# A transformer block on one NeuronCore: x in two buffers, a low part over two banks, other loads first, and new orders on all engines

## The chip, the cores and the metric

The kernel runs on one core of one Trainium2 chip. The metric is the device time of one execution in microseconds; the time given for a kernel is the median of its runs.

## What is computed

There are B = 8 items of S = 512 tokens with D = 256 channels. Each item goes through linear attention with 16 heads and through a gated feed-forward layer, both modulated by a vector c (adaptive layer norm), in float32:

```python
mod = (_silu(L0_c) @ L0_wmod).reshape(L0_c.shape[0], 6, 1, -1)
sa, ca, ga, sb, cb, gb = (mod[:, 0], mod[:, 1], mod[:, 2], mod[:, 3], mod[:, 4], mod[:, 5])
ga = (2 * (ga >= 0) - 1) * jnp.maximum(jnp.abs(ga), 0.25)      # gb the same
h = _layernorm(x, axis=-1) * (1 + ca) + sa
x = x + ga * _L0_attn_ref(h, L0_attn_w_qkv, L0_attn_b_qkv, L0_attn_w_proj, L0_attn_b_proj)
h = _layernorm(x, axis=-1) * (1 + cb) + sb
x = x + gb * _L0_ffn_ref(h, L0_ffn_w_gate, L0_ffn_w_up, L0_ffn_w_down)

# attention: softmax of q over the 16 channels of a head, softmax of k over the tokens
kv = jnp.einsum('bhsd,bhse->bhde', k, v)
out = jnp.einsum('bhsd,bhde->bhse', q, kv)                     # then the projection w_proj

# feed-forward, inner width F = 704; fp4_linear rounds x and w, in blocks of 16, to a grid of 8 magnitudes
h = _silu(fp4_linear(x, w_gate)) * fp4_linear(x, w_up)
return fp4_linear(h, w_down)
```

## The kernel before

An item is four tiles of 128 tokens (T = 4), in two pairs; the channels are two groups of 128 (KC = 2); the inner width is padded to six chunks (FC = 6, of which FULL = 5 are whole, and the last has REST = 64 rows). The engines work by hand-written programs: every engine has one list of steps, in the order in which it runs them, and waits on semaphores for the steps of the others. An item's steps, with the engine that does each:

- `stats1` (VectorE), `variance_1` (ScalarE), `power1` (GpSimd), `norm_1` (ScalarE): the first layer norm, from `x_in`.
- `turn_input`, `keys`, `queries`, `turn_keys`, `keys_input`, `keys_values`, `fold_projection`, `turn_queries`, `attend` (TensorE): the attention. In between, `attention_low`, `k_max`, `q_bias`, `q_max`, `q_sum`, `kv_mask`, `m_scale` (VectorE), `attention_input`, `attention_high`, `k_exp`, `k_tokens`, `gram_scaled`, `q_exp`, `q_turned` (ScalarE) and `q_sub`, `q_norm` (GpSimd).
- `residual` (GpSimd, line 438): x_res = x_in + a row of `rep`, the modulation rows of the item spread over the partitions. `add_residual` (VectorE) adds it to the attention's result and gives x2.
- `stats2`, `norm_2`, `modulate`, `x_amaxes`, `x_scaled`, `x_round`, `x_dequant`, `turn_x`, `x_high`, `x_low`: the second layer norm and the rounding to the grid, for a pair of tiles at a time.
- `gate_up` (TensorE), tile by tile in three parts of 512, 512 and 384 columns; `gate_silu` (ScalarE), `h_up`, `h_amaxes`, `h_scales`, `h_round` (VectorE), `h_sixfold`, `h_magnitude` (ScalarE), `h_scaled`, `h_dequant` (GpSimd): the hidden values and their rounding.
- `turn_hidden(b, t, i)` (TensorE) turns chunks 0 to 3 into the first bank of `ps_t` (i = 0), chunks 4 and 5 into the second (i = 1); `h_turned` (ScalarE, L825) copies each half as the high part; `h_low` (VectorE, line 1328, L1332 and L1335) makes the low part of each half when that half is copied; `down` (TensorE, line 1946, L1952 to L1957) waits for the half that it comes to. `down_gate` (VectorE, L1343), `finish` (GpSimd) and `store` (SyncE) end the tile.

A product of float32 accuracy is made of three fp32r products, of high and low parts (`split_product`, L1838 to L1840, and `down`).

The feed-forward of one item runs beside the attention of the next and the first steps of the one after it. The loop `Fori(1, B - 4)` on every engine makes three trips; before it and after it the same steps are written out in an order of their own. SyncE issues all DMAs, in the order of its list: `next_x(a)` (line 299) waits until the residual of the item before has read `x_in` and until its norm is done; `next_rep` waits for the last readers of `rep`; `store(b, t)` waits for `finish`.

At the start, x of item 0, c, the first third of `w_mod`, `w_qkv`, the gate/up weights in three pieces (`load_gate_up`), the rest of `w_mod` and the other weights are loaded. TensorE first turns the identity 40 times (`keep_busy`, L1998; two records each), then computes the modulation (`mod_columns`, L2005; `mod_rows`, L2028). The weights are transposed on TensorE into four PSUM banks (`turn_weight`, `w_high`, `w_low`), and those of the feed-forward are rounded to the grid first: `w_amaxes` (L1356), `w_scales`, `w_scaled`, `w_magnitude`, `w_round`, `w_dequant`. The magnitudes of the three gate/up pieces lie in PSUM, in the banks of `ps_gu`. GpSimd makes the gates of the modulation rows (`modulation_gates`), VectorE completes `rows` (`projected_rows`, L1416), and SyncE stores them to DRAM, from where `next_rep` and `next_gb` read the rows of an item back into all partitions.

## Time and profile before

| | us |
|---|---|
| median of 3 runs | 435.54 (433.99 to 435.98) |
| profiled execution, its own time | 435.15 |
| its span, from the first to the last instruction | 433.3 |
| busy: TensorE (matmul) | 398.2 (92%) |
| VectorE | 357.7 (83%) |
| ScalarE | 261.8 (60%) |
| GpSimd | 272.3 (63%) |
| mean granted clock of TensorE | 0.98 |

Times in the rows are microseconds from the start of the span, or nanoseconds where a mean of one instruction is given. PE is TensorE, PEld its weight loads, DVE VectorE, ACT ScalarE, POOL GpSimd, SP SyncE. In a row of the windows each engine has its busy time and, in brackets, its number of instructions; then come the granted clock of TensorE (1.00 is 2.4 GHz, 0.50 is 1.2 GHz), the mean share in which the core's 16 DMA engines were busy, and what they moved in GB/s. In a timeline, [.. <-..] is the idle time ahead of a row and what ended it.

### The profile page before, as it was taken

The page shows a single profiled execution, that of the slowest core. Times are in us where ns is not written, and L with a number is a line of the kernel's source. Part 1 is how long each engine was busy: PE and PEld are TensorE (multiplying, and loading weights), DVE is VectorE, ACT ScalarE, POOL GpSimd, SP SyncE. Part 2 cuts the span into 40 slices and gives each one's busy share as a digit, 9 for nine tenths or more (in the row PEclk, how much of TensorE's full clock was granted, in tenths as well). Part 3 has the DMA queues.
Part 4 walks back from the last instruction along what each step waited for, and adds up shares of the span by engine and source line. Part 5 has one row for each costly group of instructions (what it writes and reads, how often), then busy time and mean ns, then how long its engine had stood idle before and what let it go on. Part 6 is the DMA issues. An engine that isn't in the chain of part 4 may idle for free.

```text
span 433.3 us, 7505 instructions
## 1 busy us (share of the span) xinstructions
PE 398.2 (92%) x2386; PEld 346.7 (80%) x2386; DVE 357.7 (83%) x694; ACT 261.8 (60%) x510; POOL 272.3 (63%) x260
## 2 busy tenths in 40 slices
PE   8886779998999999999999999999999899868985
PEld 8756558787988988889878898889888788757875
DVE  1268879899989998999789987998889978874893
ACT  3324674788467843878567856885587747542351
POOL 3067885757576657656666757667757666643573
PEclk9998989999999999999999999999999999986999
DMA  8803002000130011100220022001300121000011
GB/s 226 279 3 97 3 2 83 27 2 4 47 81 6 0 63 48 38 2 1 88 73 0 0 85 73 0 0 33 113 0 2 34 89 37 2 0 13 2 48 50
DMA packets 17340, 18.96 MB, mean 44 GB/s; under 512 B 3728, under 2 KB 15512, under 8 KB 17312
## 3 DMA queue, kind: packets, MB, share of 16 engines
q1 hardware_dynamic: 17312, 18.61, 13.9%
q8 instruction: 15, 0.25, 0.2%
q14 instruction: 13, 0.11, 0.1%
HBM read 14.37 MB, written 4.24 MB: 43 GB/s over the span
## 4 chain that ended last, share of the span: by engine, by line
PE 36%; DVE 20%; POOL 17%; issue 16%; ACT 6%; DMA 3%; DVEq 0%; POOLq 0%; SPq 0%; ACTq 0%
PE ps_t L1832 5%; PE ps_o L1911 4%; DVE ffn L1325 4%; PE ps_gu L1838 3%; DMA x_in<-in_L_attn_x 3%; PE ps_gu L1840 3%; PE ps_gu L1839 3%; POOL hq L482 3%; PE ps_o L1998 3%; POOL x_res L442 3%; DVE hqT_l L1332 2%; PE ps_d L1952 2%; POOL ffn L476 2%; DVE h_pad L1307 2%; PE ps_o L1838 2%
## 5 line engine op out<-in xcount | busy, mean ns | idle before, releaser
L482 POOL TENSOR_TENSOR hq<-ffn,hamax 128x704 f32<-128x704 f32 x32 | 45.4, 1421 | 57.3 <-DVE ffn L1325 57.3
L1838 PE MATMUL ps_gu<-wgu_h,xT_h 128*128 128x512 f32 (+1 forms) x192 | 77.4, 403 | 1.1 <-DVE xT_l L1299 1.0
L1840 PE MATMUL ps_gu<-wgu_h,xT_l 128*128 128x512 f32 (+1 forms) x192 | 72.9, 380 | 0.0
L1839 PE MATMUL ps_gu<-wgu_l,xT_h 128*128 128x512 f32 (+1 forms) x192 | 72.8, 379 | 0.0
L1325 DVE SCALAR_TENSOR_TENSOR ffn<-ffn 128x704 f32<-128x704 f32 x64 | 57.5, 902 | 2.5 <-ACT ffn L819 1.4
L1952 PE MATMUL ps_d<-wd_h,hqT_h 128*128 128x256 f32 x192 | 56.8, 296 | 0.6 <-DVE down_g L1343 0.6
L476 POOL TENSOR_TENSOR ffn<-h_pad,hinv 128x704 f32<-128x704 f32 x32 | 45.1, 1409 | 6.5 <-ACT hinv L800 6.4
L1954 PE MATMUL ps_d<-wd_l,hqT_h 128*128 128x256 f32 x160 | 44.7, 279 | 0.0
L1955 PE MATMUL ps_d<-wd_h,hqT_l 128*128 128x256 f32 x160 | 44.6, 279 | 0.0
L1838 PEld LDWEIGHTS ps_gu<-wgu_h,xT_h 128*128 128x128 f32 x192 | 36.7, 191 | 8.4 <-issue 1.7
L825 ACT ACTIVATE hqT_h<-ps_t 128x256 fp32r<-128x256 f32 (+1 forms) x64 | 30.4, 485 | 19.9 <-PE ps_t L1832 19.5
L1840 PEld LDWEIGHTS ps_gu<-wgu_h,xT_l 128*128 128x128 f32 x192 | 36.5, 190 | 5.8
L1839 PEld LDWEIGHTS ps_gu<-wgu_l,xT_h 128*128 128x128 f32 x192 | 36.8, 192 | 5.2
L1307 DVE TENSOR_TENSOR h_pad<-ffn,ps_gu 128x704 f32<-128x704 f32 x32 | 28.1, 877 | 14.3 <-PE ps_gu L1840 7.1
L1952 PEld LDWEIGHTS ps_d<-wd_h,hqT_h 128*128 128x128 f32 x192 | 36.1, 188 | 1.4 <-DVE down_g L1343 1.1
L815 ACT ACTIVATE ffn<-ps_gu 128x704 f32<-128x704 f32 x32 | 24.2, 756 | 21.4 <-PE ps_gu L1840 21.2
L471 POOL TENSOR_TENSOR x_quant<-x_quant,xamax 128x512 f32<-128x512 f32 x16 | 17.0, 1062 | 31.7 <-DVE x_quant L1295 31.7
L1911 PE MATMUL ps_o<-m_sb,qT 128*128 128x256 f32 x128 | 32.2, 396 | 4.6 <-ACT qT L790 3.1
L490 POOL TENSOR_TENSOR late<-down_g,late 128x256 f32<-128x256 f32 x32 | 24.1, 759 | 16.8 <-DMA out<-late 10.4
L1332 DVE TENSOR_TENSOR hqT_l<-ps_t,hqT_h 128x512 fp32r<-128x512 f32 (+1 forms) x64 | 30.1, 481 | 4.5 <-ACT hqT_h L825 3.9
L1832 PE MATMUL ps_t<-ident,hq 128*128 128x128 f32 x192 | 29.3, 277 | 4.6 <-POOL hq L482 2.1
L1911 PEld LDWEIGHTS ps_o<-m_sb,qT 128*128 128x128 f32 x128 | 24.5, 199 | 8.5 <-ACT qT L790 3.6
(177 smaller groups left out, 1100.5 us busy)
## 6 DMA issues: line engine op xcount, KB each, us to landing
x_in<-in_L_attn_x SPq DMA_DIRECT2D x8, 512.0 KB, 3.5
rep<-mod_rows SPq DMA_DIRECT2D x8, 512.0 KB, 4.0
out<-late SPq DMA_DIRECT2D x32, 128.0 KB, 3.0
late<-in_L_wmod SPq DMA_DIRECT2D x1, 1024.0 KB, 8.6
rep_gb<-mod_rows SPq DMA_DIRECT2D x8, 128.0 KB, 3.2
w_rows<-in_L_attn_w_qkv SPq DMA_DIRECT2D x1, 768.0 KB, 5.7
wd_rows<-in_L_ffn_w_down SPq DMA_DIRECT2D x1, 704.0 KB, 8.8
late<-in_L_wmod SPq DMA_DIRECT2D x1, 512.0 KB, 5.2
```

The lines of the kernel that those rows point to most:

```text
L476: pool.tensor_tensor(blocks(ffn[:, t % 2, Y, :]), h_pad[:, t % 2, :, 0:BLOCK], per_block(hinv[:, t % 2, :]), ALU.mult).then_inc(h_y, 1)
L482: pool.tensor_tensor(blocks(hq[:, t % 2, 0:F]), blocks(ffn[:, t % 2, Y, :]), per_block(hamax[:, t % 2, :]), ALU.mult).then_inc(h_hq, 1)
L1325: dve.scalar_tensor_tensor(tile[:, Y, :], tile[:, MAG, :], 1.5 * MAGIC, tile[:, Y, :], ALU.max, ALU.subtract).then_inc((h_t, h_q)[i], 1)
L1332: ins = dve.tensor_tensor(flat(hqT_l[:, t % 2, c0:c1, :]), ps_t[:, i, 0:(c1 - c0) * P], flat(hqT_h[:, t % 2, c0:c1, :]), ALU.subtract)
L1832: return pe.transpose(dst, src, ident[0:src.shape[0], 0:src.shape[0]])
L1838: pe.matmul(dst, lh, rh, start=(i == 0), stop=False)
L1839: pe.matmul(dst, lh, rl, start=False, stop=False)
L1840: last = pe.matmul(dst, ll, rh, start=False, stop=(i == n - 1))
L1911: last = pe.matmul(ps_o[:, p, (t % 2) * D:(t % 2 + 1) * D], qT[:, k, t * P:(t + 1) * P], m_sb[:, k, :], start=(k == 0), stop=(k == KC - 1))
L1952: pe.matmul(ps_d[:, 0:D], hi, wd_h[:, c_, :], start=(c_ == 0), stop=False)
L1954: pe.matmul(ps_d[:, 0:D], hi, wd_l[:, c_, :], start=False, stop=False)
L1955: pe.matmul(ps_d[:, 0:D], hqT_l[:, t % 2, c_, :], wd_h[:, c_, :], start=False, stop=False)
```

## The change

- x of an item is loaded twice, into `x_in` for the norm and into `x_res` for the residual, which is added in place. `next_x` waits for the norm alone; `next_res` waits until `x2` of the item before is made.
- `h_low(b, t, 0)` makes the low part of chunks 0 to 4 in one instruction across both banks of `ps_t` (640 columns); `h_low(b, t, 1)` makes the 64 rows of the last chunk. Both wait for both copies. `down` waits for the first at chunk 0, for the second at chunk 5.
- The weights of the attention are transposed in two banks in place of four, and the first magnitude waits for neither of them.
- The first gate/up piece is loaded second, right behind x, and the second piece ahead of the rest of `w_mod`. x of item 1 and the residual's x of item 0 are loaded before `rows` are stored.
- `keep_busy` runs 18 and 2 times, not 40 and 6.
- The loop makes four trips (`Fori(1, B - 3)`) and begins half a trip later in the work of an item. In it, SyncE loads x ahead of `rep`.
- All lists have a new order, before, in and after the loop, over some 1,700 lines of the diff. Of the orders the prediction speaks of these: on ScalarE at the end, `q_turned(B - 1, 1)` stands before `h_magnitude(B - 2, 3)` and not behind it; on VectorE at the end, `add_residual(B - 1, 1)` and `x_scales(B - 1, 0)` come between the four `h_round` of tiles 2 and 3 of item 6; on TensorE at the end, `gate_up(B - 2, 2, 1)` and `gate_up(B - 2, 2, 2)` come behind `attend(B - 1, 0)`, and `down(B - 2, 2)` ahead of `gate_up(B - 1, 0, 0)`; at the start, `w_round(3)` stands behind `x_scaled(0, 1)` and not before `x_round(0, 0, 0)`, and `modulation_gates` behind `w_dequant(0)`. In VectorE's new loop the four low parts of a tile pair and `h_up` stand between the first rounding and `k_max`, in GpSimd's `residual(a)` follows `q_norm(a, 0)` near the end of the trip.

```diff
+        turned_ps = ps_t[:, :, :].rearrange("p a n -> p (a n)")
...
+        res_loaded = sem("res_loaded")
...
             def next_x(a):
-                sp.wait_ge(xres_done, a)
-                step_on(sp, sp_passed)
                 sp.wait_ge(n1_done, 2 * a)
                 step_on(sp, sp_passed)
                 load_x(a)
+
+            def next_res(a):
+                reuse(sp, x2_done, 2 * a)
+                step_on(sp, sp_passed)
+                sp.dma_start(x_res[:, :, :], x_tiles[a] if isinstance(a, int)
+                             else x_tiles[bass.ds(a, 1)].rearrange("b p t d -> (b p) t d")).then_inc(res_loaded, 16)
 
             def next_rep(a):
                 reuse(sp, xres_done, a)
@@ -310,12 +316,22 @@
                 step_on(sp, sp_passed)
                 reuse(sp, m_done, 2 * a)
                 step_on(sp, sp_passed)
+                if isinstance(a, int) and a == 0:
+                    sp.wait_ge(rows_stored, 16)
                 load_rep(a)
 
             def next_gb(b):
                 reuse(sp, d_gated, T * b)
                 step_on(sp, sp_passed)
+                if isinstance(b, int) and b == 0:
+                    sp.wait_ge(rows_stored, 16)
                 load_gb(b)
+
+            def store_rows():
+                sp.wait_ge(mod_sb, 2)
+                sp.wait_ge(gates_made, 3)
+                sp.wait_ge(rows_made, 2)
+                sp.dma_start(rows_dram, rows[:, :, :].rearrange("b r d -> b (r d)")).then_inc(rows_stored, 16)
 
...
             wmod_k = wmod.rearrange("(k p) n -> p k n", p=P)
             load_x(0)
+            load_gate_up(0)
             with nc.allow_non_contiguous_dma(reason="c is loaded with its channels on partitions"):
                 for k in range(KC):
                     sp.dma_start(cT[:, k, :], c[:, k * P:(k + 1) * P].rearrange("b p -> p b")).then_inc(c_loaded, 16)
             sp.dma_start(w_mod[:, :, 0:2 * D], wmod_k[:, :, 0:2 * D]).then_inc(wmod_loaded, 16)
             sp.dma_start(w_rows[:, :, :], w_qkv.rearrange("(r p) k -> p r k", p=P)).then_inc(wqkv_loaded, 16)
-            load_gate_up(0)
+            load_gate_up(1)
...
-            load_gate_up(1)
             load_gate_up(2)
             sp.dma_start(wd_rows[:, :, :], w_down.rearrange("(r p) k -> p r k", p=P)).then_inc(down_loaded, 16)
-            sp.wait_ge(mod_sb, 2)
-            sp.wait_ge(gates_made, 3)
-            sp.wait_ge(rows_made, 2)
-            sp.dma_start(rows_dram, rows[:, :, :].rearrange("b r d -> b (r d)")).then_inc(rows_stored, 16)
-            sp.wait_ge(rows_stored, 16)
+            next_x(1)
+            next_res(0)
+            store_rows()
             next_rep(0)
-            next_x(1)
+            next_x(2)
+            next_res(1)
             next_rep(1)
+            next_x(B - 5)
+            next_res(2)
             next_gb(0)
-            next_x(2)
+            store(0, 0)
             next_rep(2)
-            next_x(B - 5)
-            store(0, 0)
             store(0, 1)
             next_gb(1)
-            next_rep(B - 5)
             store(0, 2)
-            next_x(B - 4)
-            next_gb(2)
             store(0, 3)
 
             def step(b):
-                m, a, n, far = b + 1, b + 2, b + 3, b + 4
+                m, a, n = b + 1, b + 2, b + 3
                 store(b, 0)
-                next_rep(n)
                 store(b, 1)
                 store(b, 2)
+                next_x(n)
+                next_rep(a)
+                next_gb(m)
                 store(b, 3)
-                next_x(far)
-                next_gb(a)
-
-            with sp.Fori(1, B - 4) as b:
+                next_res(a)
+
+            with sp.Fori(1, B - 3) as b:
                 step(b)
 
...
             def residual(a):
-                pool.wait_ge(x_loaded, 16 * (a + 1))
+                pool.wait_ge(res_loaded, 16 * (a + 1))
                 pool.wait_ge(rep_loaded, 16 * (a + 1))
-                reuse(pool, x2_done, 2 * a)
-                pool.tensor_tensor(x_res[:, :, :], x_in[:, :, :],
+                pool.tensor_tensor(x_res[:, :, :], x_res[:, :, :],
                                    rep[:, 1:2, :].to_broadcast([P, T, D]), ALU.add).then_inc(xres_done, 1)
...
             def w_high(i):
                 dst = (wq_h, wv_T, wk_h, wp_T)[i]
                 act.wait_ge(wt_ps, i + 1)
-                act.activation(flat(dst[:, :, :]), weight_banks[i], ACT.Copy).then_inc(wt_hi, 1)
+                act.activation(flat(dst[:, :, :]), weight_banks[2 + i % 2], ACT.Copy).then_inc(wt_hi, 1)
 
             def w_magnitude(i):
                 n = W_SIZE[i]
                 if i > 0:
                     act.wait_ge(w_qdone, i)
                 act.wait_ge(w_ydone, i + 1)
-                if i == 0:
-                    act.wait_ge(wt_lo, 1)
-                    act.wait_ge(wt_hi, 2)
                 act.activation(W_ABS[i], w_y[i][:, 0:n], ACT.Abs, scale=MAGIC).then_inc(w_absdone, 1)
...
             def h_low(b, t, i):
-                dve.wait_ge(hqT_hi[i], T * b + t + 1)
                 reuse(dve, d_ps, T * b + t - 1)
-                c0, c1 = (0, 4) if i == 0 else (4, FULL)
-                ins = dve.tensor_tensor(flat(hqT_l[:, t % 2, c0:c1, :]), ps_t[:, i, 0:(c1 - c0) * P],
-                                        flat(hqT_h[:, t % 2, c0:c1, :]), ALU.subtract)
-                if i:
-                    ins = dve.tensor_tensor(hqT_h[0:REST, t % 2, FULL, :], ps_t[REST:P, i, P:2 * P],
+                dve.wait_ge(hqT_hi[1], T * b + t + 1)
+                if i == 0:
+                    dve.wait_ge(hqT_hi[0], T * b + t + 1)
+                    ins = dve.tensor_tensor(flat(hqT_l[:, t % 2, :, :]), turned_ps[:, 0:FULL * P],
+                                            flat(hqT_h[:, t % 2, 0:FULL, :]), ALU.subtract)
+                else:
+                    ins = dve.tensor_tensor(hqT_h[0:REST, t % 2, FULL, :], turned_ps[REST:P, FULL * P:FC * P],
                                             hqT_h[REST:P, t % 2, FULL, :], ALU.subtract)
                 ins.then_inc(hqT_done[i], 1)
...
             def w_low(i):
                 dst, hi = ((wq_l, wq_h), None, (wk_l, wk_h))[i]
                 dve.wait_ge(wt_hi, i + 1)
-                dve.tensor_tensor(flat(dst[:, :, :]), weight_banks[i], flat(hi[:, :, :]), ALU.subtract).then_inc(wt_lo, 1)
+                dve.tensor_tensor(flat(dst[:, :, :]), weight_banks[2 + i % 2], flat(hi[:, :, :]), ALU.subtract).then_inc(wt_lo, 1)
...
             stats1(0)
             c_gate()
+            w_amaxes(0)
+            w_scales(0)
+            w_low(0)
+            w_amaxes(1)
             attention_low(0, 0)
-            w_low(0)
-            w_amaxes(0)
+            attention_low(0, 1)
+            w_scales(1)
+            w_round(0)
             w_low(2)
-            attention_low(0, 1)
-            w_scales(0)
-            w_amaxes(1)
             key_units()
-            shifted_values()
-            w_scales(1)
             q_bias(0, 0)
-            projected_rows()
+            stats1(1)
             q_max(0, 0)
             k_max(0, 0)
             w_amaxes(2)
             k_max(0, 1)
-            w_round(0)
+            shifted_values()
+            w_round(1)
             w_scales(2)
             q_sum(0, 0)
+            projected_rows()
             q_bias(0, 1)
-            w_round(1)
+            gu_low(0)
             q_max(0, 1)
+            k_inverse(0)
             w_amaxes(3)
-            k_inverse(0)
+            w_scales(3)
             kv_mask(0)
-            stats1(1)
+            q_sum(0, 1)
             m_scale(0)
-            q_sum(0, 1)
...
             def down(b, t):
                 reuse(pe, d_gated, T * b + t)
                 for c_ in range(FC):
-                    if c_ in (0, 4):
-                        pe.wait_ge(hqT_done[c_ // 4], T * b + t + 1)
+                    if c_ in (0, FULL):
+                        pe.wait_ge(hqT_done[c_ // FULL], T * b + t + 1)
                     hi = hqT_h[:, t % 2, c_, :]
...
             def after_hidden(i, b, t):
-                pe.wait_ge(hqT_done[i], T * b + t + 1)
+                pe.wait_ge(hqT_done[0], T * b + t + 1)
+                if i:
...
-                        last = turn(weight_banks[i][:, o:o + P], src[:, part + r, k * P:(k + 1) * P])
+                        last = turn(weight_banks[2 + i % 2][:, o:o + P], src[:, part + r, k * P:(k + 1) * P])
...
-            keep_busy(40)
+            keep_busy(18)
             mod_columns()
+            turn_weight(0)
             turn_input(0, 0)
-            turn_weight(0)
             after_mod_columns()
             turn_input(0, 1)
             turn_weight(1)
+            after_weight(0)
             turn_weight(2)
-            after_input(0, 0)
-            keep_busy(6)
+            keep_busy(2)
+            pe.wait_ge(wt_lo, 1)
+            queries(0, 0)
             mod_rows(0)
-            after_input(1, 0)
             mod_rows(1)
-            after_mod_rows(0)
-            shifted_values()
-            turn_weight(3)
-            pe.wait_ge(wt_lo, 2)
-            queries(0, 0)
-            projected_rows()
             after_queries(0, 0)
             pe.wait_ge(wt_lo, 2)
             keys(0, 0)
             keys(0, 1)
+            after_mod_rows(0)
+            shifted_values()
+            turn_weight(3)
+            turn_gate_up(0)
+            after_shifted_values()
             turn_keys(0, 0)
             turn_keys(0, 1)
             queries(0, 1)
+            after_keys_turned(1, 0)
+            projected_rows()
             keys_input(0)
+            turn_queries(0, 0)
+            turn_gate_up(1)
             after_queries(1, 0)
             pe.wait_ge(wt_hi, 2)
             keys_values(0)
```

## Rows read from the trace of the kernel before

**Rows 1.** Windows, one loop trip, then the sum and mean of four trips
```profile
220.68:266.77 46.09, 45.59 (x278) 40.06 (x277) 41.50 (x83) 32.32 (x61) 30.76 (x30) 1.00 0.12 36
...
sum 184.13, PE 181.69 PEld 160.00 DVE 167.05 ACT 125.83 POOL 123.43; mean PE 45.42 PEld 40.00 DVE 41.76 ACT 31.46 POOL 30.86
```

**Rows 2.** Timeline of TensorE in a trip: start us, us, what
```profile
235.16 0.28 PE L1954 MATMUL ps_d<-wd_l,hqT_h 128*128 128x256 f32 x1
235.28 0.28 PE L1955 MATMUL ps_d<-wd_h,hqT_l 128*128 128x256 f32 x1
```

**Rows 3.** Windows, the first 60 us: busy us (x), then PEclk, DMA share, GB/s
```profile
0.00:20.00 20.00, 16.46 (x121) 16.22 (x122) 3.18 (x12) 8.02 (x17) 3.49 (x15) 1.00 0.88 273
20.00:40.00 20.00, 16.11 (x83) 11.30 (x82) 14.80 (x25) 7.59 (x17) 13.45 (x10) 0.91 0.10 29
40.00:60.00 20.00, 14.05 (x75) 11.12 (x74) 17.41 (x38) 12.36 (x27) 16.83 (x17) 0.97 0.09 28
```

**Rows 4.** Timeline of TensorE from the start to the first feed-forward product
```profile
1.99 11.95 PE L1998 MATMUL ps_o<-ident 128*128 128x128 f32 x80 [1.99 <-POOL ident L500]
...
13.77 1.85 PE L2005 MATMUL ps_t<-cT_silu,late 128*128 128x8 f32 x16
...
35.27 1.97 PE L1832 MATMUL ps_t<-ident,expk 128*128 128x128 f32 x8 [3.89 <-ACT expk L764]
...
48.21 1.97 PE L1911 MATMUL ps_o<-m_sb,qT 128*128 128x256 f32 x8 [1.48 <-DVE m_sb L1252]
...
74.16 0.47 PE L1838 MATMUL ps_gu<-wgu_h,xT_h 128*128 128x512 f32 x1
```

**Rows 5.** Timeline of SyncE's DMA issues at the start
```profile
2.47 1.78 SPq L346 DMA_DIRECT2D late<-in_L_wmod  x1
4.29 0.47 SPq L347 DMA_DIRECT2D w_rows<-in_L_attn_w_qkv  x1
```

**Rows 6.** The page's DMA issues: xcount, KB each, median us to landing
```profile
x_in<-in_L_attn_x SPq DMA_DIRECT2D x8, 512.0 KB, 3.5
...
w_rows<-in_L_attn_w_qkv SPq DMA_DIRECT2D x1, 768.0 KB, 5.7
...
late<-in_L_wmod SPq DMA_DIRECT2D x1, 512.0 KB, 5.2
```

**Rows 7.** Timeline of VectorE at the start: in brackets the idle time before
```profile
18.66 0.69 DVE L1210 TENSOR_TENSOR hT_l<-ps_t,hT_h 128x512 fp32r<-128x512 f32 x1 [12.30 <-ACT hT_h L758]
...
30.89 0.41 DVE L1416 TENSOR_TENSOR rows<-rows,qT 8x256 f32<-8x256 f32 x1 [2.04 <-POOL rows L536]
```

**Rows 8.** Groups of VectorE by shape: xcount | busy, mean ns | idle before
```profile
L1332 DVE TENSOR_TENSOR hqT_l<-ps_t,hqT_h 128x512 fp32r<-128x512 f32 x32 | 21.9, 683 | 4.4 <-ACT hqT_h L825 3.9
...
L1332 DVE TENSOR_TENSOR hqT_l<-ps_t,hqT_h 128x128 fp32r<-128x128 f32 x32 | 9.0, 280 | 0.0
...
L1356 DVE TENSOR_REDUCE wamax<-ffn 128x64 f32<-128x1024 f32 x2 | 2.4, 1184 | 0.0
```

**Rows 9.** Chain that ended last, in a trip: start us, us, what
```profile
260.19 2.41 POOL x_res L442
...
262.98 3.43 DMA x_in<-in_L_attn_x
```

**Rows 10.** Windows towards the end, and from the last trip to the end
```profile
380.00:384.00 4.00, 3.91 (x13) 3.15 (x14) 2.68 (x5) 0.26 (x2) 2.65 (x2) 0.59 0.00 0
392.00:396.00 4.00, 3.38 (x8) 2.71 (x9) 2.57 (x5) 0.23 (x1) 1.81 (x3) 0.50 0.10 35
312.62:433.30 120.68, 104.40 (x613) 90.34 (x611) 94.02 (x177) 62.73 (x120) 70.72 (x65) 0.96 0.08 25
```

**Rows 11.** Timeline of TensorE in the attention of item 7 and after it
```profile
380.09 3.54 PE L1911 MATMUL ps_o<-m_sb,qT 128*128 128x256 f32 x8 [2.47 <-ACT qT L790]
...
390.09 1.11 PE L1832 MATMUL ps_t<-ident,x_quant 128*128 128x128 f32 x4 [1.90 <-DVE hqT_l L1332]
```

**Rows 12.** Timeline of ScalarE there
```profile
378.76 0.79 ACT L819 ACTIVATE ffn<-ffn 128x704 f32<-128x704 f32 x1 [2.03 <-POOL ffn L476]
379.45 0.58 ACT L790 ACTIVATE qT<-ps_t 128x512 f32<-128x512 f32 x1
```

1204 lines of the change are left out of this document (506 added, 698 removed).

## The prediction

> **What bounds the kernel now.** I read the windows of the steady loop first. Four trips take 184.1 us, 46.0 each; TensorE is busy for 45.4 of a trip, VectorE for 41.8, and the clock is granted in full [rows 1]. Modelled ends can flatter a busy figure, so I looked at starts: inside a down product one 128x256 matmul begins every 0.12 us [rows 2], with no hole. The loop is TensorE's, with VectorE some 4 us behind. The change takes no matmul out of it, so a trip can give back about 0.6 us at best. What is left are the two ends. In the first 60 us TensorE is busy for 16.5, 16.1 and 14.1 us of each 20 [rows 3], and 12 us of that is filler: 80 records (40 transposes of the identity) that end at 13.9 us [rows 4]. From the last trip to the end it idles 16.3 us of 120.7, and the clock falls twice, to means of 0.59 and 0.50 in two windows of 4 us (0.50 is 1.2 GHz) [rows 10], around waits of 2.5 and 1.9 us [rows 11]. Between 74 us, where the first feed-forward product starts [rows 4], and the last trip TensorE hardly stops, so what the start gains should travel unchanged to the end.
>
> **The change, part by part.**
>
> *Filler and first loads.* The first part of w_mod was issued at 2.47 us and landed 5.2 us later, at 7.7 [rows 5, 6]; its first matmul began at 13.77, when the filler was over [rows 4]. The difference, 6.1 us, is the filler's. The change cuts 40 transposes to 18, 36 of the 80 records. By an even pace they end at 2.0 + 11.95 x 36/80 = 7.4 us; I allow for a slower beginning and say 8.5. Against this the first gate/up piece (512 KB) is now issued before c and w_mod. w_rows (768 KB) was issued at 4.29 and landed 5.7 us later, at 10.0, 2.3 us behind w_mod [rows 5, 6]; 512 KB cost 1.5 us at that pace, at most 3.5 (a whole x load [rows 6]). w_mod then comes between 9.2 and 11.2; I take 9.4, nearer the first, since all these loads are in flight together. First useful matmul at 9.4 and not 13.8: **-4.4 us**, between -2.5 and -6.1.
>
> *VectorE in the hole.* It idled 12.3 us before 18.66 [rows 7]. The early piece puts its block maximum (1.18 us [rows 8]), its scales, a low part and its rounding there, some 5 us that stood after 19 us. The transposed weights now share two banks, so a transpose waits for a low part (0.68 us for 512 columns [rows 8]) and the copy before it, 1.3 us in a stretch that waits for loads anyway: nothing. If that cover is gone it is 1.3 us. In exchange the magnitudes no longer wait for these banks.
>
> *The maxima of item 0.* VectorE stood 2.04 us in front of `rows`, for GpSimd's gates, with the maxima of keys and queries queued behind it [rows 7], and the transposed keys could start at 35.27, after TensorE had waited 3.9 us [rows 4]. Now the maxima come first and `rows` later. But `stats1(1)` stands before them, and x of item 1 is queued behind all the weights. Its landing I put at 22 to 24 us (the weights' last issue at about 14 us, and 8 to 10 us for what is queued before it), so maxima at 24 to 27, transposed keys at about 28.5: **-6.5 us** against 35.27, in which the -4.4 is contained. `rows` themselves come at some 32.5 us and not 30.9; with a store and a load of 4 us each the first rep is there at about 40 us, and the first attention product, at 48.2 before [rows 4], follows at 41 to 42.
>
> *Until the loop.* From there VectorE sets the pace. It has some 5 us less to do, and the rounding of w_down moves behind the first blocks of x. I let **-6 us** reach the loop, with ends at -1 (VectorE spends it again) and -9.
>
> *x in two buffers.* Before, GpSimd's residual read x_in for 2.41 us, and only then x was loaded, 3.43 us [rows 9], with the statistics behind. Now x_in is free after `norm_1`, and x_res has a load of its own behind `add_residual`; the addition is done in place, at the same 2.4 us. SyncE issues one more 512 KB load an item, 3.5 us [rows 6] in 46, where the DMA share was 0.12 [rows 1]. In the new trip `next_x` stands behind the third store, and holds up `next_rep` and `next_gb` no longer than that store did; `next_res` waits for `x2_done` of the item in attention, which comes in mid-trip, and `residual` is wanted near the trip's end. It is covered; if not, GpSimd stops with `h_scaled` and `q_norm` queued behind, 3.5 us an item. VectorE's wait for x goes, but TensorE was full: **0**, between -0.6 and +0.6 a trip.
>
> *Low part over two banks.* 512 columns took 0.683 us, 128 took 0.280 [rows 8]: 1.05 ns a column and 146 ns for each instruction. One of 640 is 0.82, so VectorE saves 0.15 a tile, 0.6 an item, which TensorE covers. It now starts when both halves are copied, and `down` needs all of it for its first chunk. In the last tile nothing covers that: **+0.4 us**.
>
> *The loop turned by half a trip, four trips instead of three.* The same work: 0.
>
> *The end.* The second attention product of item 7 began at 380.09 after 2.47 us of waiting for its copy [rows 11], and that copy stood on ScalarE behind a magnitude that started at 378.76 and took 0.79 [rows 12]. The product took 3.54 us in the low clock, where the first one of the kernel took 1.97 [rows 4]. The new order puts the copy before the magnitude (-2), splits VectorE's run of roundings, and gives TensorE two gate/up parts and one `down` more as cover before the first gate/up of item 7. Of 16.3 us of idle time and 1.6 us for each low clock I take **-4 us**, between +1 and -8.
>
> Sum against the profiled execution: span 433.3 - 6 - 4 + 0.4 = 423.7, and 1.85 around the span (435.15 - 433.3): 425.6. The median of the runs is 0.4 above the profiled execution: **426.0 us**.
>
> **The clock.** TensorE's wait of 3.9 us before 35.27 [rows 4] lies in a stretch with a mean clock of 0.91 [rows 3], and the late waits come with 0.59 and 0.50 [rows 10, 11]. Less filler leaves new pauses: one before w_mod, one before the maxima of the keys. The Trainium skill, "TensorE: Matmul & The Clock Gate", section "Why this matters for your kernels", says that a pause between bursts of matmuls can send the array back to half rate, so that the shorter filler would cost something. By it the sum would be rival A's; the trace agrees that low clocks come with waits.
>
> **Rivals.**
>
> A. *Low clocks at the start.* Shorter filler brings two or three more stretches in which TensorE works at half speed. One costs 3.54 - 1.97 = 1.6 us by the attention product [rows 4, 11], so 426 + 3.2 to 4.8: **430**. For: rows 3 and 4. Against: the early stretch waits on loads and copies more than on matmuls. 0.1.
>
> B. *VectorE takes it back.* It is at 91% in the loop [rows 1]; if the filling region up to 120 us is VectorE's alone, the start yields 2 us and the end 1: 433.3 - 3 + 0.4 + 1.85 = **432.5**. For: 41.8 of 46.0. Against: VectorE too gets work out of the way early. 0.18.
>
> C. *Slower: the low part closes the loop.* VectorE now waits for both copies of a tile before any low part, and behind it stand the key maxima and low parts that the next keys need. If this adds 2.5 us to each of four trips and to the items before and after, 15 us stand against my 10: **441**. It decides from 10/6 = 1.7 us an item, a trip of 47.7. For: four such waits an item, and only 4 us of slack. Against: the new order puts other work between copy and low part. 0.12.
>
> D. *Nothing arrives:* the new lists only trade waits: 435. 0.05.
>
> The forecast has 0.55, and 421 to 430.5 as its own range. Over all, 419.5 to 436 leaves out the slower part of C and the far end of the gains. A measurement of this kernel tells about 0.5% (2.2 us): the forecast, A and most of B are faster (0.78); the rest of B, some of D and C within it (0.11); the remainder slower (0.11).
>
> **What would show it.** First matmul on w_mod near 9.4 us; transposed keys near 28.5; first attention product near 42; first gate/up near 67. A trip of 46.0, with the statistics waiting for no load. TensorE's idle time from the last trip to the end down from 16 to 12 us, and one low clock less. A trip over 47 us makes C right; an early start with the first gate/up still past 71 makes B right; more low clocks before 70 us make A right.

## The result, and the profile after

| | before | after |
|---|---|---|
| median of 6 runs each | 434.93 us (433.96 to 435.98) | **415.35 us** (414.04 to 417.67) |
| profiled execution, its span | 433.3 | 415.9 (own time 417.67) |
| mean granted clock | 0.98 | 0.99 |

The ratio is 0.956, 95% interval 0.954 to 0.959: 19.6 us faster. The forecast was 426.0, and its range ended at 419.5. The direction was right; I had forecast 8.9 us of the 19.6.

The page of the new kernel: busy times, then two lines of the 40 slices (VectorE's busy tenths, the granted clock):

```profile
PE 388.5 (93%) x2334; PEld 337.0 (81%) x2334; DVE 360.7 (87%) x662; ACT 248.5 (60%) x500; POOL 273.6 (66%) x260
...
DVE  3788999999989899999989898999899979876981
...
PEclk9999999999999999999999999999999999998998
```

In the line of the clock a 9 stands for 90% or more. It falls below that in slices 37 and 40 alone, where the kernel before was lower in the windows behind 20 us [rows 3]. VectorE is dense from the third slice on.

Windows of the new kernel: the first 60 us [rows 3], a loop trip [rows 1], and the end [rows 10]:

```profile
0.00:20.00 20.00, 14.98 (x93) 12.59 (x94) 10.67 (x22) 8.97 (x19) 8.46 (x19) 1.00 0.92 275
20.00:40.00 20.00, 16.62 (x93) 12.42 (x92) 17.62 (x34) 11.16 (x27) 15.49 (x14) 1.00 0.24 79
40.00:60.00 20.00, 18.29 (x110) 15.53 (x110) 19.23 (x43) 14.77 (x34) 16.69 (x17) 1.00 0.24 80
...
168.78:214.34 45.56, 45.33 (x279) 39.79 (x277) 41.94 (x79) 29.66 (x59) 30.86 (x30) 1.00 0.15 49
...
360.00:380.00 20.00, 14.53 (x82) 11.98 (x80) 15.46 (x28) 8.30 (x18) 10.81 (x11) 0.91 0.01 1
380.00:400.00 20.00, 18.17 (x106) 15.51 (x105) 17.23 (x25) 7.81 (x16) 10.84 (x9) 1.00 0.08 27
400.00:415.90 15.90, 9.56 (x63) 8.68 (x63) 5.53 (x10) 3.48 (x6) 6.32 (x8) 0.89 0.15 51
```

VectorE is busy for 47.5 us of the first 60, before 35.4. A trip takes 45.5 us and not 46.0 to 46.3. Behind 360 us TensorE still idles, and the clock drops there as before. The drop is at the first tile of item 7; the same stretch in the profile of e12 (an experiment below, with the same steps up to there) has none. The new kernel, then e12:

```profile
374.67:380.22 5.55, 5.55 (x19) 4.42 (x19) 3.13 (x5) 1.62 (x3) 1.28 (x2) 0.69 0.00 1
...
374.70:378.69 3.99, 3.99 (x18) 3.30 (x19) 2.93 (x5) 1.62 (x3) 0.00 (x0) 1.00 0.01 2
```

The tile takes 5.55 us in the first and 3.99 in the second. So a mark of the new kernel's profile behind 375 us is 1.6 us late by its clock, and a later kernel is compared there with e12 and e16 as well.

TensorE's timeline at the start of the new kernel [rows 4], and VectorE's [rows 7]:

```profile
1.97 6.34 PE L1874 MATMUL ps_o<-ident 128*128 128x128 f32 x36 [1.97 <-POOL ident L509]
...
9.46 1.92 PE L1881 MATMUL ps_t<-cT_silu,late 128*128 128x8 f32 x16 [1.15 <-DMA late<-in_L_wmod]
...
28.59 1.06 PE L1706 MATMUL ps_t<-ident,expk 128*128 128x128 f32 x8 [1.91 <-ACT expk L749]
...
41.11 1.89 PE L1785 MATMUL ps_o<-m_sb,qT 128*128 128x256 f32 x8
...
62.65 0.47 PE L1712 MATMUL ps_gu<-wgu_h,xT_h 128*128 128x512 f32 x1 [0.38 <-DVE xT_l L1234]
```

```profile
8.28 1.21 DVE L1292 TENSOR_REDUCE wamax<-ffn 128x64 f32<-128x1024 f32 x1
...
16.82 1.16 DVE L1306 SCALAR_TENSOR_TENSOR ffn<-ps_gu,ffn 128x1024 f32<-128x1024 f32 x1
...
22.96 1.41 DVE L1135 BATCH_NORM_STATS2 bn<-x_in 128x6 f32<-128x256 f32 x4 [1.09 <-DMA x_in<-in_L_attn_x]
```

Step by step against the forecast: filler over at 8.3 (8.5 said), w_mod at 9.46 (9.4), transposed keys at 28.59 (28.5), attention at 41.11 (41 to 42). Then the forecast ends: the first gate/up product starts at 62.65, 11.5 us ahead of the old 74.16 [rows 4], where I had let 6 arrive, at 67. By the same product of item 3 the lead is 12.6 us (199.80 against 212.37), of item 6 14.7, of item 7 18.0 (374.67 against 392.62). Of the 6.4 us between item 0 and item 7, the low part is 2.8 (e1) and the new end 2.4 (e2). At the end of the two profiled spans the lead is 17.4. The profiled execution of the new kernel is 2.3 us above its median, of which 1.6 are the low clock at item 7; the window from 408 to 412 us had a low clock too (0.64).

### The profile page after: what moved, and what is told of

It is laid out like the page before. It is cut to its first block, busy times and chain, and to the rows that moved or that the text cites. A ratio compares the mean times of both kernels' runs of the same rounds, so it can differ in the third digit from the quotient of the medians.

```text
span 415.9 us, 7475 instructions
## 1 busy us (share of the span) xinstructions
PE 388.5 (93%) x2334; PEld 337.0 (81%) x2334; DVE 360.7 (87%) x662; ACT 248.5 (60%) x500; POOL 273.6 (66%) x260
## 4 chain that ended last, share of the span: by engine, by line
PE 68%; DVE 9%; POOL 8%; issue 6%; SPq 3%; DMA 2%; ACT 2%; POOLq 0%; DVEq 0%
PE ps_t L1706 10%; PE ps_gu L1712 10%; PE ps_gu L1713 9%; PE ps_gu L1714 9%; PE ps_o L1785 5%; PE ps_o L1751 4%; PE ps_d L1826 4%; PE ps_d L1829 3%; PE ps_d L1828 3%; PE ps_o L1712 2%; DMA x_in<-in_L_attn_x 2%; PE ps_o L1713 2%; PE ps_o L1714 2%; DVE hqT_l L1268 2%; PE ps_o L1768 1%
## 5 line engine op out<-in xcount | busy, mean ns | idle before, releaser
L491 POOL TENSOR_TENSOR hq<-ffn,hamax 128x704 f32<-128x704 f32 x32 | 46.6, 1456 | 55.7 <-DVE ffn L1260 55.7
L485 POOL TENSOR_TENSOR ffn<-h_pad,hinv 128x704 f32<-128x704 f32 x32 | 45.2, 1415 | 10.7 <-ACT hinv L785 10.3
L810 ACT ACTIVATE hqT_h<-ps_t 128x512 fp32r<-128x512 f32 (+1 forms) x64 | 28.9, 483 | 19.2 <-PE ps_t L1706 18.9
L804 ACT ACTIVATE ffn<-ffn 128x704 f32<-128x704 f32 x32 | 25.2, 788 | 11.9 <-POOL ffn L485 11.4
L1785 PE MATMUL ps_o<-m_sb,qT 128*128 128x256 f32 x128 | 30.4, 380 | 0.7 <-ACT qT L775 0.7
L1828 PEld LDWEIGHTS ps_d<-wd_l,hqT_h 128*128 128x128 f32 x160 | 30.7, 192 | 0.1
L1706 PE MATMUL ps_t<-ident,hq 128*128 128x128 f32 x192 | 26.8, 274 | 4.2 <-POOL hq L491 1.8
L1829 PEld LDWEIGHTS ps_d<-wd_h,hqT_l 128*128 128x128 f32 x160 | 30.6, 191 | 0.0
```

Source lines behind the costliest of these rows:

```text
L485: pool.tensor_tensor(blocks(ffn[:, t % 2, Y, :]), h_pad[:, t % 2, :, 0:BLOCK], per_block(hinv[:, t % 2, :]), ALU.mult).then_inc(h_y, 1)
L491: pool.tensor_tensor(blocks(hq[:, t % 2, 0:F]), blocks(ffn[:, t % 2, Y, :]), per_block(hamax[:, t % 2, :]), ALU.mult).then_inc(h_hq, 1)
L810: act.activation(flat(hqT_h[:, t % 2, c0:c1, :]), ps_t[:, i, 0:(c1 - c0) * P], ACT.Copy).then_inc(hqT_hi[i], 1)
L1706: return pe.transpose(dst, src, ident[0:src.shape[0], 0:src.shape[0]])
L1785: last = pe.matmul(ps_o[:, p, (t % 2) * D:(t % 2 + 1) * D], qT[:, k, t * P:(t + 1) * P], m_sb[:, k, :], start=(k == 0), stop=(k == KC - 1))
L1828: pe.matmul(ps_d[:, 0:D], hi, wd_l[:, c_, :], start=False, stop=False)
```

## The experiments

Eighteen kernels. "Gate/up 0" and "7" are the start of the first gate/up product of these items in the profiled execution, "trip" the time from item 4 to item 5. Most medians are of 4 runs, which spread over 1 to 5 us, so in the totals I read nothing under 2 us; the times inside a trace repeat better (gate/up 4 of the new kernel, e9 and e12 within 0.2 us), as long as the clock is the same in both. The ratio of a kernel is to runs of the kernel before that were taken together with it (their medians are 434.3 to 435.3).

| kernel | median | ratio (95%) | gate/up 0 | trip | gate/up 7 |
|---|---|---|---|---|---|
| before | 434.93 | | 74.16 | 46.1 | 392.62 |
| after | 415.35 | 0.956 (0.954-0.959) | 62.65 | 45.5 | 374.67 |
| e1 low part in halves | 418.60 | 0.963 (0.958-0.967) | 62.60 | 45.8 | 377.47 |
| e2 old end, halves | 423.27 | 0.974 (0.970-0.979) | 61.92 | 45.8 | 379.84 |
| e3 old start, halves | 432.13 | 0.992 (0.990-0.995) | 73.59 | 45.8 | 390.83 |
| e4 filler back | 418.39 | 0.961 (0.956-0.966) | 65.76 | 45.5 | 377.54 |
| e5 w_round(3) early | 421.73 | 0.972 (0.965-0.979) | 65.90 | 45.4 | 378.96 |
| e6 old loads | 421.09 | 0.970 (0.963-0.978) | 68.02 | 45.7 | 379.92 |
| e7 before + two x buffers | 431.69 | 0.992 (0.990-0.995) | 73.18 | 45.4 | 388.68 |
| e8 before + filler, rows | 432.00 | 0.996 (0.992-0.999) | 70.27 | 46.1 | 388.41 |
| e9 copy late | 416.92 | 0.961 (0.956-0.966) | 62.85 | 45.4 | 376.29 |
| e10 down late | 418.40 | 0.964 (0.961-0.967) | 62.48 | 45.4 | 374.36 |
| e11 old last tiles | 417.88 | 0.963 (0.959-0.966) | 62.27 | 45.5 | 374.08 |
| e12 finish early | 416.31 | 0.959 (0.955-0.963) | 62.92 | 45.4 | 374.70 |
| e13 = e7 + e8 | 431.61 | 0.993 (0.991-0.996) | 75.47 | 45.4 | 389.81 |
| e14 = e13 + loads, w_round(3) | 442.11 | 1.016 (1.011-1.021) | 76.20 | 45.5 | 399.29 |
| e15 x after the residual | 453.21 | 1.043 (1.038-1.048) | 62.75 | 56.2 | 414.92 |
| e16 x of item 1 earlier | 416.17 | 0.959 (0.953-0.966) | 62.83 | 45.4 | 374.50 |
| e17 = e13, residual(0) later | 429.57 | 0.986 (0.982-0.990) | 71.13 | 45.5 | 386.74 |
| e18 = e17 + early piece | 430.93 | 0.990 (0.985-0.995) | 72.17 | 45.4 | 387.26 |

### e1 to e3: low part, end and start

**e1.** The low part back in halves:

```diff
+                dve.wait_ge(hqT_hi[i], T * b + t + 1)
+                c0, c1 = (0, 4) if i == 0 else (4, FULL)
...
-                    if c_ in (0, FULL):
+                    if c_ in (0, 4):
```

> Low part undone in the new kernel: each half of a tile is subtracted when its own copy is there (512, then 128 columns and 64 rows), and down waits for the second half at chunk 4. VectorE then pays 0.15 us a tile more (0.6 us of a 45.5 us trip). Theory cover (the low part was worth nothing, as in my sum): within 1 us of 415.4, trip 45.5. Rival merge (the single instruction is what shortened the trip from 46.05 to 45.5): trip 46.0 and the total 417.5 to 419. Rival wait (the merged form makes down wait longer, so undoing it helps): 412 to 414.

A trip of e1, by the windows:

```profile
201.88:247.65 45.77, 45.10 (x278) 39.78 (x277) 42.21 (x83) 29.66 (x60) 30.82 (x31) 1.00 0.15 48
```

The trip is 0.3 us longer; item 1 starts its gate/up 1.3 us later (110.99 against 109.68), item 7 2.8. The total is 3.3 us higher. Neither "cover" nor "wait": the total is that of the merge rival, the trip is not (45.8, where it had 46.0), so the single instruction made 0.3 of the 0.6 us by which the trip fell. VectorE's 0.15 us a tile were not covered: in this trace VectorE is busy for 42.2 of the 45.8 us and TensorE for 45.1 (45.3 of 45.6 in the new kernel's trip). One thing more is in this price: the edit also lets TensorE wait for both halves at every `after_hidden`, in lists that were made for one instruction.

**e2.** The new kernel with the old lists behind the loop, for example on TensorE:

```diff
+            turn_x(7, 0)
+            turn_hidden(6, 3, 1)
+            gate_up(7, 0, 0)
...
+            turn_x(7, 1)
+            down(6, 2)
```

> The new kernel up to the end of its loop, with the old order of GpSimd, ScalarE, VectorE, TensorE and SyncE from there on (low part in halves as in e1, which the old order needs). The start of gate/up stood 14.5 us earlier than in the old kernel at item 6 and the end 17.4 us. Theory ends apart (the new end is worth what the traces differ by behind the loop, some 3 to 6 us): 419 to 421. Rival start only (the end follows from the earlier start, because the old end waits for loads and steps that now come earlier): within 1.5 us of e1. My forecast gave the end 4 us: 419.4.

Against e1, which shares the halves, 4.7 us more. The start of gate/up(7, 3, 0) is 7.2 us later (397.09 against 389.85), the end of the span 4.3 (421.4 against 417.1). The new end is worth what I said (-4), in another form: TensorE reaches the last tile 7 us sooner, and from there to the end it takes 3 us longer. Much of the 7 us is clock. The first tile of item 7, in e2 and then in e1:

```profile
379.84:386.54 6.70, 6.70 (x19) 5.54 (x19) 2.10 (x4) 1.40 (x4) 2.13 (x3) 0.55 0.06 20
...
377.47:381.45 3.98, 3.98 (x18) 3.28 (x19) 2.92 (x5) 1.62 (x3) 0.00 (x0) 1.00 0.00 0
```

At about half the clock the tile takes 2.7 us more.

**e3.** The old lists of the four compute engines ahead of the loop, with the old filler and four weight banks; loads and x buffers stay new.

> The new kernel with the old order of GpSimd, ScalarE, VectorE and TensorE ahead of the loop, with the 40 and 6 filler turns, four weight banks and the low part in halves; the loads keep their new order and x its two buffers. Theory orders (the 11.5 us at the first gate/up come from the orders and the filler): first gate/up at 73 to 75 us, total 425 to 427. Rival loads (a good part comes from x of items 1 and 2 and the gate/up pieces arriving earlier and from the second x buffer): first gate/up at 66 to 70 and total 418 to 422.

The first gate/up is back at 73.59, so the new loads and buffers alone gave the start 0.6 us: orders, filler and weight banks did, together. That is "orders" at this mark; the total is 5 us above what that theory gave. The total is 13.5 us above e1; 11.0 of it stand at the first gate/up, 10.5 at item 1, and 13.4 at item 2 (169.47 against 156.12): 2.8 come at the seam to the new loop, so this run's total overstates the start.

### e4 to e6: which step of the start

**e4.** `keep_busy(40)` and `keep_busy(6)`.

> Only the filler back to 40 and 6 turns in the new kernel. The first product on w_mod then starts at about 13.8 us and not 9.46. Theory carried (TensorE sets the start): first gate/up 4.4 to 5.3 us later (67 to 68), total 419.5 to 420.5. Rival slack (VectorE and the loads set the time of the first gate/up): first gate/up at most 2 us later, total 415.5 to 417.5. My forecast let the start's whole 6.5 us contain 4.4 of filler.

3.1 us later at the first gate/up and 2.9 at item 7: carried through unchanged, but smaller than the 4.4 at the first product on w_mod (13.87 against 9.46). Both the theory (4.4 or more) and the rival (2 at most) are missed.

**e5.** w_down's rounding back before the first block of x:

```diff
+            w_round(3)
             x_round(0, 0, 0)
...
             x_scaled(0, 1)
-            w_round(3)
```

> In the new kernel w_round(3) (two instructions of 1.62 us on VectorE) is put back before x_round(0, 0, 0), where the old kernel has it. Theory VectorE bound (VectorE is busy 9.5 of each 10 us between 30 and 60 us, so what is moved behind the first blocks of x is time gained there): first gate/up 3.2 us later (65.9), total 418 to 419. Rival passes through: first gate/up later by 3 us but made up by item 1, total within 1 us of 415.4, since VectorE has the same work in all by the first hidden values.

3.25 us at the first gate/up, the length of the two instructions, and 4.3 at item 7. The median is 6.4 higher, more than the theory had. TensorE's wait ahead of turn_x(0, 0), and the window behind it:

```profile
63.28 1.11 PE L1706 MATMUL ps_t<-ident,x_quant 128*128 128x128 f32 x4 [3.45 <-POOL x_quant L480]
```

```profile
61.00:68.00 7.00, 4.72 (x13) 3.64 (x14) 6.21 (x10) 1.57 (x3) 5.64 (x4) 0.51 0.00 1
```

VectorE holds GpSimd's x_dequant, and that TensorE. The longer stop costs clock as well: the first tile of item 0 takes 5.86 us (65.90 to 71.76) and not 4.29, and item 1 is 4.6 us late. This is the step I had named and not priced.

**e6.**

```diff
             load_x(0)
-            load_gate_up(0)
...
+            load_gate_up(0)
-            load_gate_up(1)
```

> The new kernel with the gate/up pieces loaded where they were: the first behind w_qkv, the second behind the biases. VectorE's work on the first piece (some 5 us) can then not start at 8.3 us; w_mod comes some 0.5 to 1.5 us earlier. Theory early piece (the hole of VectorE filled by it is a large part of the start's gain): first gate/up 2 to 4 us later, total 417.5 to 419.5. Rival (VectorE's order holds it until 13 us anyway, other steps cover it): within 1 us of 415.4, or up to 1 us faster by the earlier w_mod.

5.4 us at the first gate/up, 5.2 at item 7, and 5.7 in the median, more than either forecast. The traces of VectorE and of TensorE's first queries product:

```profile
11.46 1.22 DVE L1292 TENSOR_REDUCE wamax<-ffn 128x64 f32<-128x1024 f32 x1 [2.86 <-DMA ffn<-in_L_ffn_w_gate]
...
17.84 1.22 DVE L1292 TENSOR_REDUCE wamax<-ffn 128x64 f32<-128x1024 f32 x1 [3.80 <-DMA ffn<-in_L_ffn_w_up]
```

```profile
20.40 0.55 PE L1712 MATMUL ps_o<-wq_h,hT_h 128*128 128x256 f32 x1 [5.21 <-DVE hT_l L1145]
```

VectorE now stops twice at its maxima, 6.7 us, with the low part of the first transposed input queued behind the second, and TensorE stops behind that for 5.2. So e6 shows that the new lists need the new loads; a price of the loads in other lists it does not show. The three undone singly add to 3.1 + 3.25 + 5.4 = 11.8 against 11.5; since the last contains a new wait, I take that as near, not as a sum of independent parts. Two steps of the start were never undone alone in the new lists, VectorE's key maxima ahead of `rows` and the two weight banks; what each is worth there stays open.

### e7, e8, e13, e14, e17, e18: the same steps in the old lists

**e7.** The kernel before with a load of its own for x_res.

```diff
-                sp.wait_ge(xres_done, a)
-                step_on(sp, sp_passed)
...
+            next_res(a)
             next_rep(a)
```

> The kernel before with only x in two buffers: next_x waits for the norm alone, next_res ahead of each next_rep. My sum gave it 0 (plus or minus 0.6 a trip): 434 to 436. Rival (the wait of the statistics for x in each item holds VectorE, which sets the ends and the trip of 46.05): trip 45.8 and total 431 to 433. Rival (rep comes later behind the added load): 436 to 438.

A trip of e7, then the statistics in a trip of the kernel before and in e7:

```profile
210.88:256.26 45.38, 45.06 (x279) 40.08 (x277) 41.50 (x83) 32.31 (x61) 30.68 (x29) 1.00 0.16 49
```

```profile
220.34 1.41 DVE L1200 BATCH_NORM_STATS2 bn<-x_in 128x6 f32<-128x256 f32 x4 [1.06 <-DMA x_in<-in_L_attn_x]
...
217.91 1.41 DVE L1210 BATCH_NORM_STATS2 bn<-x_in 128x6 f32<-128x256 f32 x4
```

VectorE's wait of about 1 us for x in a trip is gone, and the trip went from 46.1 to 45.4. Of the 3.9 us at item 7, 1.0 stands already at the first gate/up, and 1.7 come in the two trips from item 3 to item 5. I had given this 0, since "TensorE was full". It was not: it idled some 0.6 us a trip [rows 1], and its busy time fell too, from 45.6 to 45.1 us for as many products, so the busy figure itself held time that could be given back. The median is 3.3 us lower, as much as the low part gives in the new kernel.

**e8.** `keep_busy(18)`, `keep_busy(2)`, and

```diff
-            projected_rows()
             q_max(0, 0)
             k_max(0, 0)
             w_amaxes(2)
             k_max(0, 1)
+            projected_rows()
...
             turn_keys(0, 0)
+            after_projected_rows()
             turn_keys(0, 1)
```

> The kernel before with 18 and 2 filler turns and with VectorE's projected_rows moved behind the two key maxima (the 2.04 us wait for GpSimd's gates goes from the way to the transposed keys). Theory additive (these two steps are worth in the old kernel what I gave the start, 6 us): transposed keys at 29 to 30, first gate/up at 68 to 70, total 429 to 431. Rival VectorE keeps the rest (the new orders of VectorE are needed to carry it): transposed keys 4 to 6 us earlier but first gate/up at 71 to 73, total 432 to 434.

TensorE at the transposed keys and the attention, and GpSimd's residual(0):

```profile
28.77 1.09 PE L1832 MATMUL ps_t<-ident,expk 128*128 128x128 f32 x8 [2.62 <-ACT expk L764]
...
45.43 1.97 PE L1911 MATMUL ps_o<-m_sb,qT 128*128 128x256 f32 x8 [1.06 <-DVE m_sb L1252]
```

```profile
35.21 2.36 POOL L442 TENSOR_TENSOR x_res<-x_in,rep 128x1024 f32<-128x1024 f32 x1 [5.58 <-DMA rep<-mod_rows]
```

The keys come at 28.77, 6.5 us earlier, exactly the forecast; the attention only 2.8, the first gate/up 3.9 (70.27, where the theory had 68 to 70 and the rival 71 to 73), the median 3 (432.0, as the rival had it). Later rows mean a later rep, and the old list of GpSimd has residual(0) early: it waited 5.6 us (1.4 in the kernel before), with w_dequant and q_sub queued behind it, for which TensorE stops in turn.

**e13.** Both together.

> The kernel before with two x buffers (e7), 18 and 2 filler turns and projected_rows behind the key maxima (e8), its orders otherwise kept. Alone they gave 3.3 and 3.0 us. Theory additive: 428 to 429.5, trip 45.4, first gate/up at 69 to 70. Rival overlap (both fill the same idle time of TensorE): 430.5 to 432.

431.6, no better than either, and the first gate/up at 75.47 is later than in the kernel before. GpSimd's wait grew to 7.8 us, and in the window around it TensorE ran at the lower of its two levels throughout:

```profile
40.00:50.00 10.00, 6.21 (x18) 4.49 (x19) 3.15 (x11) 4.78 (x10) 8.22 (x9) 0.50 0.00 1
```

(0.50 is 1.2 GHz.) The attention product took 3.75 us there, and 1.89 in the new kernel. This is my rival A, in the old lists: more pauses, low clocks. The Trainium skill, "TensorE: Matmul & The Clock Gate", section "Why this matters for your kernels", has that a pause between bursts can send the array back to half rate. This trace agrees: TensorE stood 3.17 us before 41.81, in that window.

**e14.** The new load order as well, VectorE's w_amaxes(0) and w_scales(0) behind c_gate, and w_round(3) behind x_scaled(0, 1).

> As e13, and the first gate/up piece loaded second, the second piece ahead of the rest of w_mod, VectorE's maxima and scales of the first piece (1.9 us) right behind c_gate, and w_round(3) behind x_scaled(0, 1), as in the new kernel; all other orders stay old. In the new kernel these two were worth 5.4 and 3.25 us at the first gate/up. Theory steps (each is worth the same in any order): first gate/up at 62 to 64, total 421 to 423. Rival orders (the early piece pays only when its rounding too comes ahead of the keys): first gate/up at 65 to 68, total 424.5 to 427.5.

7 us slower than the kernel before. GpSimd and TensorE:

```profile
86.96 2.58 POOL L535 TENSOR_TENSOR wd_rows<-w_rows,wscale 128x1408 f32<-128x1408 f32 x1 [8.76 <-DVE w_rows L1383]
```

```profile
89.59 1.11 PE L1842 MATMUL ps_d<-ident,wd_rows 128*128 128x128 f32 x4 [6.87 <-POOL wd_rows L535]
```

w_dequant(3) kept its old place on GpSimd while the rounding that it waits for was moved: it stood 8.8 us, and the transposition of w_down on TensorE 6.9. Between tile 1 and tile 2 of item 0, 19.5 us pass, in e13 10.5. From the first gate/up of item 0 to that of item 1 it is 57.2 us, in e13 48.4. A move that gives 3.25 us in the new lists costs nine in the old ones. Both forecasts (421 to 427.5) are missed by far. Whether it would pay there too with w_dequant(3) moved along was not run.

**e17.** As e13, with residual(0) behind q_norm(0, 1) on GpSimd.

> As e13 (old kernel, two x buffers, less filler, rows behind the key maxima), with GpSimd's residual(0) moved behind q_norm(0, 1), as the new kernel has it. Theory queue (its wait of 7.8 us for rep held the gate/up weights): that wait is gone, first gate/up at 67 to 70 (e13: 75.5, of it some from low clocks; e8: 70.3), total 426 to 429. Rival (VectorE sets this stretch in the old order anyway): first gate/up at 70 to 73, total 429.5 to 432.

GpSimd's stop is gone, the first attention product starts at 41.61, where the new kernel has it, and the first gate/up is still at 71.13. TensorE, then VectorE:

```profile
41.61 1.97 PE L1921 MATMUL ps_o<-m_sb,qT 128*128 128x256 f32 x8 [1.27 <-DVE m_sb L1262]
...
48.83 3.78 PE L1921 MATMUL ps_o<-m_sb,qT 128*128 128x256 f32 x8 [3.05 <-ACT qT L800]
```

```profile
45.99 0.69 DVE L1270 TENSOR_TENSOR late<-ps_o,x_res 128x512 f32<-128x512 f32 x1 [3.01 <-POOL x_res L452]
```

Now VectorE waits 3.0 us for the residual that was put off, and the second attention product 3.05 us for its copy, in a low clock again. The total is 2 us below e13, with overlapping spreads; with 71.13 and 429.6 it is the rival's case, that VectorE sets this stretch in the old order.

**e18.** e17 with the early piece, w_round(3) in its old place.

> As e17, and the first gate/up piece loaded second, the second ahead of the rest of w_mod, with VectorE's maxima and scales of the first piece right behind c_gate; w_round(3) stays where it was. Theory steps (once the queue is gone, the early piece pays in the old orders too): 2 us or more under e17 at the first gate/up and at the end. Rival orders (it pays only with its rounding ahead of the keys, as in the new lists): within 1 us of e17.

1.0 us later at the first gate/up, equal in total. The rival holds. I read it so that maxima ahead are worth nothing while the rounding of the piece (at 30.0 us here, at 16.8 in the new kernel) still stands between the key maxima and the attention; a kernel with that rounding moved as well was not run.

### e9 to e12: the end

**e9.** q_turned(B - 1, 1) behind h_magnitude(B - 2, 3).

> In the new kernel q_turned(B - 1, 1) is put back behind h_magnitude(B - 2, 3) on ScalarE. Theory (my step, that this exchange is worth 2 us): the second attention product of item 7 starts 0.8 us or more later, total 416.5 to 418. Rival (the exchange only moves a wait that TensorE has anyway): start of gate/up of item 7 within 0.5 us of the new kernel's, total 415 to 416.

TensorE at the attention product, and the window of it:

```profile
362.96 1.31 PE L1785 MATMUL ps_o<-m_sb,qT 128*128 128x256 f32 x4 [1.39 <-ACT qT L775]
```

```profile
362.96:366.00 3.04, 3.04 (x10) 2.36 (x11) 1.17 (x2) 0.00 (x0) 1.97 (x1) 0.63 0.00 0
```

The attention product starts 0.6 us later (362.96 against 362.38), its wait is 1.39 us and not 0.69, and the clock falls behind it, which makes gate/up 7 1.6 us late. Tile 1 of item 7 then begins at 380.27, where the new kernel's profile has 380.22; but that one has its own low clock ahead of this mark. Against e12 and e16, which have none (378.69 and 378.49), it is 1.6 and 1.8 us late. The median is 1.6 higher, within the spread. So the traces give the exchange some 1.6 us, near my 2, of which about one is the clock; the totals do not settle it.

**e10.** down(B - 2, 2) back behind gate_up(B - 1, 1, 2).

> In the new kernel down(B - 2, 2) is put back behind gate_up(B - 1, 1, 2). Theory cover (TensorE has nothing else to do before the first gate/up of item 7, where it waits for the low part of x): TensorE idles 1.5 to 2.2 us more there, the start of gate_up(B - 1, 2, 0) is unchanged or up to 2 us later, total 416 to 417.5. Rival (the 2.2 us are only shifted and fill a hole behind it): total 414.5 to 415.5.

TensorE ahead of item 7, in the new kernel and then in e10:

```profile
372.60 0.66 PE L1706 MATMUL ps_t<-ident,x_quant 128*128 128x128 f32 x4 [0.25 <-DVE hqT_l L1268]
...
374.67 0.58 PE L1712 MATMUL ps_gu<-wgu_h,xT_h 128*128 128x512 f32 x1 [1.41 <-DVE xT_l L1234]
```

```profile
372.24 0.71 PE L1706 MATMUL ps_t<-ident,x_quant 128*128 128x128 f32 x4 [2.23 <-DVE hqT_l L1268]
...
374.36 0.79 PE L1712 MATMUL ps_gu<-wgu_h,xT_h 128*128 128x512 f32 x1 [1.41 <-DVE xT_l L1234]
```

The wait grows by 2.0 us, and the first tile behind it runs in a low clock:

```profile
374.36:380.70 6.34, 6.34 (x18) 5.04 (x19) 3.08 (x5) 1.62 (x3) 1.76 (x2) 0.59 0.01 4
```

It takes 6.34 us, and 3.99 in e12. gate_up(B - 1, 3, 0) comes 16.6 us behind the first gate/up of item 7; in the new kernel's profile it is 13.9, in e12 and e16, without the low clock, 12.4. Of these 4.2 us, 2.4 are the clock and the rest is down(6, 2) itself, which now stands behind gate/up 7. All four runs are above every run of the new kernel, and all four have a mean clock of 0.987 to 0.992. The cover was real, and over half of its price is the clock that a stop costs; this one step is over half of what the new end is worth.

**e11.** The old order of the last two tiles only.

> The new kernel with the old order of the four compute engines from gate_up(B - 1, 3, 0), h_up(B - 1, 2), h_sixfold(B - 1, 1) and h_scaled(B - 1, 1) on. From the start of gate_up(B - 1, 3, 0) to the end of the span the old kernel took 24.2 us, the new one 27.4 in the profiled run and 26.0 in e5 and e6. Theory (the new order of the last tiles gives back 2 to 3 us): total 412.5 to 413.5. Rival (the longer tail follows from the earlier arrival: the rounding chain of the last tiles on VectorE, ScalarE and GpSimd ends no earlier): total 415 to 416.

2.5 us slower, if with touching spreads, and outside both forecasts. TensorE ahead of turn_hidden(7, 1, ...):

```profile
397.41 1.54 PE L1706 MATMUL ps_t<-ident,hq 128*128 128x128 f32 x6 [4.24 <-DVE hqT_l L1268]
```

With the merged low part, which has to wait for both copies, the old order leaves a hole of 4.2 us. One instruction, h_low(7, 0, 0), also had to move behind h_scales(7, 3), since it now needs the second copy. The longer tail of the new kernel is therefore not a fault of its order that the old one would mend.

**e12.** GpSimd's finish(6, 2) and finish(6, 3) earlier. In the new kernel VectorE waits for them:

```profile
406.81 0.42 DVE L1279 TENSOR_TENSOR down_g<-ps_d,rep_gb 128x256 f32<-128x256 f32 x1 [2.29 <-POOL late L499]
```

> In the new kernel GpSimd does finish(B - 2, 2) ahead of h_dequant(B - 1, 2) and finish(B - 2, 3) ahead of h_dequant(B - 1, 3), where it idled 1.9 and 3.9 us, so that VectorE's down_gate(B - 1, 2) no longer waits (2.29 us) with the last low parts queued behind it. Theory (this wait is what the tail gives back): the last low part 1 to 2 us earlier, total 413.5 to 414.5. Rival (the last tile's turn and copy set the low part, not the wait): total 415 to 416.

That wait went (VectorE still stands 1.6 us there, for nothing that the profile shows), and TensorE's last wait for a low part did not:

```profile
407.67 0.35 PE L1826 MATMUL ps_d<-wd_h,hqT_h 128*128 128x256 f32 x1 [1.74 <-DVE hqT_l L1268]
```

The last low part starts at 406.69, 19.6 us behind gate_up(7, 3, 0), and 19.1 in the new kernel and in e5. Its turn and copy set it. No gain.

### e15 and e16

**e15.** In the loop, x only behind the residual, as with one buffer:

```diff
-                next_x(n)
                 next_rep(a)
                 next_gb(m)
                 store(b, 3)
                 next_res(a)
+                sp.wait_ge(xres_done, n)
+                step_on(sp, sp_passed)
+                next_x(n)
```

> In the loop of the new kernel, x of the next item is loaded only when the residual of the item before is done, as with one buffer (next_x behind next_res, with a wait for the residual); ahead of and behind the loop nothing changes. The residual stands near the end of GpSimd's trip, the statistics near the end of VectorE's, and the load takes 3.4 us. Theory (the second buffer is what lets the new trip be 45.5): trip 47 to 50, total 421 to 433. Rival, as my sum had it (covered): trip 45.5 to 46.1, total 415.4 to 418.

A trip of 55 to 56 us, far above both forecasts. VectorE's waits (in total, times, longest):

```profile
DVE bn L1137 <- DMA x_in<-in_L_attn_x: 39.0, 5, 8.8
```

That is 8.7 us for each of the four loads of the loop (the first load of the kernel is the fifth), and in the trip from 209.84 the mean clock fell to 0.94 and later to 0.90, which is part of the price. In the old loop the second buffer is worth 0.7 us a trip, in the new one 10: there the residual stands at the end of GpSimd's trip and the statistics at the end of VectorE's.

**e16.** next_x(1) ahead of the third gate/up piece.

> In the new kernel next_x(1) is issued ahead of the third gate/up piece and of w_down. VectorE waited 1.09 us for that load at 22.96, with the maxima of the keys behind it, and TensorE 1.91 us for the copy at 28.59. Theory (this load is the next bound): transposed keys 0.8 to 1.1 us earlier, total 414 to 415. Rival (the third piece, which now lands later, takes it back at its maximum at 26.0): total 415 to 416.5.

```profile
28.26 1.06 PE L1706 MATMUL ps_t<-ident,expk 128*128 128x128 f32 x8 [0.71 <-ACT expk L749]
```

TensorE's wait there is 0.7 us and not 1.9. But this is not the load's doing: e9, e12 and e15, in which it was not moved, have the same row, with 0.71 to 0.72 us of waiting and the transposed keys at 28.16 to 28.35. What these four share is a low clock ahead of it, here

```profile
12.00:16.00 4.00, 4.00 (x23) 4.00 (x22) 2.04 (x3) 2.87 (x5) 0.34 (x1) 0.57 1.07 368
```

and with it the keys come at 22.67 to 22.86 and not at 21.92, late enough for x of item 1 to be there. Against those three the earlier load gives nothing that can be seen, neither at the transposed keys nor at the first gate/up (62.83; 62.75 to 62.92). The total is the rival's.

No kernel of the eighteen is shown to be faster than the changed one.

## Why the prediction was right and wrong

The 10.7 us between my 426.0 and the measured 415.35 lie, by the runs, in the start (11.5 us at the first gate/up, 6 in my sum), in the low part (3.3 gained by e1, 0.4 lost in my sum) and in the end (4.7 by e2, 4 in my sum): 5.5, 3.7 and 0.7. These prices come from different base kernels and need not add up. Of the second x buffer, e15 shows only what the new loop loses without it, not what of the 10.7 us it gave.

- **Start, -4.4 and -6.5 us.** Right on every mark up to the attention at 41: `rows` at 32.5, x of item 1 at 23. Of the filler's 4.4 us, 3.1 reach the first gate/up (e4).
- **"Until the loop: -6 us reach the loop".** The step that failed. 11.5 reached the first gate/up. I had let 25 us pass from the attention to it, as before (26.0); it took 21.5. Of the 4.4 us missing against my 67, 3.25 are w_down's rounding, which I had named in that very sentence and given no price (e5). The other 1.1 is for the most part the attention, at 41.1 and not 42. What I called a risk (VectorE spends it again) is what happens in the old lists (e8, e13, e17), of which e17 meets my marks up to 41 us and has 71 left at the first gate/up.
- **x in two buffers, 0.** Wrong: 0.7 us a trip, 3.3 in total, alone in the old lists (e7). "TensorE was full" rested on 45.4 of 46.0 [rows 1]; the 0.6 us of idle time that I had myself called the most a trip can give back were there to be had, and a little more, and they went with VectorE's wait for x. In the new loop its absence costs 10 us a trip (e15).
- **Low part, 0 and +0.4.** Wrong in sign: it is worth 3.3 us (e1), 0.3 a trip, 1.3 by item 1 and 0.6 more by item 2. The instruction of 640 columns took the 0.82 us that I had worked out, so 0.15 us a tile was the right price; the cover was missing.
- **Loop turned, 0.** With the old start lists the seam costs 2.8 us (e3); in the new kernel item 1 to item 2 takes 44.5 us and not 42.8, with 274 matmuls in it and not 257, so no cost of a seam is seen.
- **The end, -4.** Right in size (4.7 by e2), and for the reasons given: the cover by down(6, 2) (e10), and the exchange of copy and magnitude, which the traces put at 1.6 us where I had 2 (e9; the medians do not settle it). In both, more than half is clock that a stop of TensorE costs, as I had counted it with 1.6 us for each low clock. What splitting the roundings gives was not run. TensorE's idle time over the last 120.7 us went from 16.3 to 14.1 and not to 12, and the new kernel's profile has two low clocks there, as the old one had; two of its six runs had none.
- **Rival A** (low clocks): none at the start in the new kernel's profile, where the old one had two before 70 us, but see the last section: its mechanism is there and its price is not. It describes e13. **Rival B** (VectorE takes it back) describes the old lists. **Rival C**: a trip of 45.5, not 47.7; the merged low part closes the loop only where the order isn't made for it (e11). **D** fell.

The large misses have one form: a saving on VectorE was priced at 0, since TensorE was "full", or not priced at all. VectorE was busy for 91% of a trip, and its stops were TensorE's.

## What to carry to other kernels

When hand-written lists change together, price each moved step on every engine that waits for it: the same move gave 3.3 us in one set of lists and cost nine in another, where its consumer was not moved along and another engine stood waiting for it. An engine at 98% is not full; its last 0.6 us a trip come from somewhere, and the row that ends its partner's wait says where. Before two traces are compared at a mark, look at the clock ahead of it in both: here 1.6 us of clock in one profile hid the price of e9, and another would have passed for the effect of e16. And where a sentence of a forecast says that work moves behind a mark, its whole duration belongs into the sum at that mark.

## What was not expected of the hardware

Fewer products in a row at the start cost clock in some executions, and next to no time. The filler fell from 80 records to 36. The four profiles with the long filler (before, e3, e4, e7) have a clock of 1.00 from 8 to 20 us; of the sixteen with the short one, eight do as well, seven (e5, e9, e12, e14, e15, e16, e18) run at the lower level for some 3 us between 11 and 17, a few us behind TensorE's wait for w_mod, which ends at 9.3 to 9.6, and e6 falls while it stands before 20.40. The time it costs is small. In the kernels with the new start up to the first gate/up, this product begins at 62.75 to 62.92 with the low clock (e9, e12, e15, e16) and at 61.92 to 62.65 without it (the new kernel, e1, e2, e10, e11), 0.5 us apart in the mean. The kernel before, with twice the filler, fell to 0.50 around its waits of 3.9 us [rows 4] and 2.2 us; the new kernel's profile kept 1.00 from there up to item 7.

Two of the six runs of the new kernel had a mean clock of 1.000 (spans 412.3 and 412.4 us), the other four 0.987 to 0.994 (413.4 to 415.9). So a good part of its spread goes with the clock, though not all: two runs with 0.992 lie 2.5 us apart.
